# Loads with the field as outermost dimension, a second tile of x, and layer 0's rows spread over the partitions

### What does this kernel compute?

```python
# F = 32 fields, D = 64, layer sizes (128, 128), batch 512, all float32
def _cin(x, weights, biases):                 # x: [512, 32, 64]
    hidden, finals = x, []
    for i, (w, b) in enumerate(zip(weights, biases)):
        size = w.shape[0]
        z = einsum('bhd,bfd->bhfd', hidden, x).reshape(B, hidden.shape[1] * F, D)
        y = relu(einsum('bcd,oc->bod', z, w) + b[None, :, None])
        if i != n_layers - 1:
            hidden, direct = y[:, :size // 2, :], y[:, size // 2:, :]
        else:
            direct = y
        finals.append(direct)
    return concatenate(finals, axis=1).sum(-1)   # [512, 192]
```

### What was edited?

The loads of `rot` and `x4` change the order of their dimensions: the field is outermost and the rotation k inside it, so that partition 32k + f becomes partition 4f + k. `x4` then no longer has the order that the split for layer 1 needs, so a second load brings x in the old order into a tile of its own, `xr` (256 KB per block more), which `xz` reads. The load of `x4` is issued ahead of the four of `rot`, without the wait for `xz`. Layer 0's output rows are reordered by the weights' columns: hidden rows stand on even partitions, so that each hidden copy reads 16 rows at a distance of eight partitions, and the direct rows on odd ones. ScalarE's sums of layer 0 therefore run over all 128 partitions, and write what they copy to a tile `unused`. The zeros of one weight tile come from the host, not from a memset.

```diff
--- before.py
+++ after.py
@@ -107,7 +107,9 @@
         pick = sb("pick", [P, UNITS, P], F32R)
         bias0, bias1 = sb("bias0", [P, 1]), sb("bias1", [P, 1])
-        x4 = sb("x4", [P, 2, C])
+        x4, xr = sb("x4", [P, 2, C]), sb("xr", [P, 2, C])
         rot = sb("rot", [P, 2, 4, C])
         rot16 = sb("rot16", [P, 2, C])
@@ -120,7 +122,10 @@
         bh, bl = sb("bh", [P, B_RING, 2, C], F32R), sb("bl", [P, B_RING, 2, C], F32R)
         ah, al = sb("ah", [P, A_RING, 2, C], F32R), sb("al", [P, A_RING, 2, C], F32R)
         y0r, y1r = sb("y0r", [P, C]), sb("y1r", [P, C])
+        unused = sb("unused", [P, C])
         hid8 = sb("hid8", [P, HID_RING, QUARTERS, C])
         sums0, sums1 = sb("sums0", [P, N // D]), sb("sums1", [P, N // D])
@@ -211,14 +216,16 @@
                 def load_rot(j, s_in=s_rot_in[n % 2]):
-                    rows = bass.AP(x_rows.tensor, x_rows.offset + KK * j * N, [[N, KK], [N, F], [1, N]])
+                    rows = bass.AP(x_rows.tensor, x_rows.offset + KK * j * N, [[N, F], [N, KK], [1, N]])
                     sp.dma_start(rot[:, n % 2, j, :], rows[:, :, cols]).then_inc(s_in, 16)
                 def load_x4():
+                    rows = bass.AP(x_rows.tensor, x_rows.offset, [[N, F], [0, KK], [1, N]])
+                    sp.dma_start(x4[:, n % 2, :], rows[:, :, cols]).then_inc(s_x4_in[n % 2], 16)
+                def load_rot16():
                     rows = bass.AP(x_rows.tensor, x_rows.offset, [[0, KK], [N, F], [1, N]])
-                    sp.dma_start(x4[:, n % 2, :], rows[:, :, cols]).then_inc(s_x4_in[n % 2], 16)
-                def load_rot16():
+                    sp.dma_start(xr[:, n % 2, :], rows[:, :, cols]).then_inc(s_rot16_in[n % 2], 16)
                     for row in (F, 3 * F):
                         sp.dma_start(rot16[row:row + F, n % 2, :],
                                      x_rows[16:16 + F, cols]).then_inc(s_rot16_in[n % 2], 16)
@@ -238,10 +245,10 @@
                     sp.wait_ge(s_square_used, n - 1)
                 else:
                     sp.wait_ge(s_square_low, splits0_done(n - 2, past))
+                load_x4()
                 for j in range(4):
                     load_rot(j)
                 sp.wait_ge(s_xz, n - 1 + past)
-                load_x4()
                 load_rot16()
             def copy_hidden(n, past):
@@ -250,7 +257,7 @@
                 sp.wait_ge(s_relu0, n + 1 + past)
                 for q in range(QUARTERS):
                     s_in = (s_hid_a_in, s_hid_b_in)[q // 2][n % 2]
-                    copies = y0r[q * H:(q + 1) * H, :].unsqueeze(1).broadcast_to([H, G, C])
+                    copies = y0r[4 * (q % 2) + 2 * (q // 2):P:G, :].unsqueeze(1).broadcast_to([H, G, C])
                     sp.dma_start(hid8[:, n % HID_RING, q, :], copies).then_inc(s_in, 16)
             load(0, 0)
@@ -265,7 +272,7 @@
             def put_wr():
-                sp.wait_ge(s_zeros, 2)
+                sp.wait_ge(s_zeros, 1)
                 sp.wait_ge(s_wr_high, 1)
                 sp.wait_ge(s_wr_low, 1)
                 for row, w in ((F, wr_high), (F + 16, wr_low), (3 * F, wr_high), (3 * F + 16, wr_low)):
@@ -287,7 +294,7 @@
             blocks(sp, iteration)
             sp.wait_ge(s_sum0, SB * NB)
-            sp.dma_start(out[0:HID, :], sums0[HID:P, :]).then_inc(s_out, 16)
+            sp.dma_start(out[0:HID, :], sums0[1:P:2, :]).then_inc(s_out, 16)
             sp.wait_ge(s_sum1, NB)
             sp.dma_start(out[HID:HID + P, :], sums1[:, :]).then_inc(s_out, 16)
             sp.wait_ge(s_out, 32)
@@ -324,14 +331,12 @@
                                              rot[:, n % 2], ALU.mult), s_square, squares_done(n, past))
             def xz_products(n, past):
-                if n < SQUARES_DVE:
-                    pool.wait_ge(s_x4_in[n], 16)
-                pool.wait_ge(s_rot16_in[n % 2], landed(2, n, past))
+                pool.wait_ge(s_rot16_in[n % 2], landed(3, n, past))
                 if n >= 1:
                     pool.wait_ge(s_xz_low, n + past)
                 if 1 <= n <= NATIVE0:
                     pool.wait_ge(s_rest_used, n)
-                done(nc.gpsimd.tensor_tensor(xz[:, :], x4[:, n % 2, :], rot16[:, n % 2, :], ALU.mult),
+                done(nc.gpsimd.tensor_tensor(xz[:, :], xr[:, n % 2, :], rot16[:, n % 2, :], ALU.mult),
                      s_xz, n + 1 + past)
             def square_low(n, past):
@@ -381,8 +386,7 @@
         def _(act):
             act.dma_start(w0a, w0_near[0:512, :].rearrange("(j p) o -> p j o", p=P)).then_inc(s_w0_in, 16)
-            act.dma_start(w0b[:, 1:4, :], w0_far[128:512, :].rearrange("(j p) o -> p j o", p=P)).then_inc(s_w0_in, 16)
-            act.dma_start(w0b[F:P, 0, :], w0_far[F:P, :]).then_inc(s_w0_in, 16)
+            act.dma_start(w0b, w0_far[0:512, :].rearrange("(j p) o -> p j o", p=P)).then_inc(s_w0_in, 16)
             act.wait_ge(s_pick1, 2)
             nc.scalar.activation(pick[:, :, :].rearrange("p t o -> p (t o)"), picks, ACT.Copy).then_inc(s_pick, 1)
@@ -411,8 +415,8 @@
             def sum0(n, i, past):
                 act.wait_ge(s_relu0, n + 1 + past)
-                rows = y0r[HID:P, i * D:(i + 1) * D]
-                nc.scalar.activation(rows, rows, ACT.Copy, accum_out=sums0[HID:P, bass.ds(n * SB + i + SB * past, 1)]
+                nc.scalar.activation(unused[:, i * D:(i + 1) * D], y0r[:, i * D:(i + 1) * D], ACT.Copy,
+                                     accum_out=sums0[:, bass.ds(n * SB + i + SB * past, 1)]
                                      ).then_inc(s_sum0, 1)
             def relu1(b, past):
@@ -474,10 +478,7 @@
         def _(dve):
             nc.vector.memset(y1r[:, :], 0.0).then_inc(s_warm_zero, 1)
             nc.vector.memset(rot16[:, :, :], 1.0).then_inc(s_ones, 1)
-            nc.vector.memset(w0b[0:F, 0, :], 0.0).then_inc(s_zeros, 1)
             nc.vector.memset(wr[:, :].bitcast(F32), 0.0).then_inc(s_zeros, 1)
-            dve.wait_ge(s_zeros, 1)
             def first_squares(n, j):
                 dve.wait_ge(s_x4_in[n], 16)
@@ -489,7 +490,7 @@
                                         rot[:, n, j:j + 2], ALU.mult).then_inc(s_first_squares, 1)
             first_squares(0, 0)
-            dve.wait_ge(s_w0_in, 48)
+            dve.wait_ge(s_w0_in, 32)
             nc.vector.tensor_tensor(w0s[:, :, :], w0a, w0b, ALU.add).then_inc(s_w0_sum, 1)
             dve.wait_ge(s_wr_in, 32)
             nc.vector.tensor_tensor(rs[:, :], ra, rb, ALU.add).then_inc(s_wr_sum, 1)
@@ -692,11 +693,14 @@
     x = x.transpose(1, 0, 2).reshape(F_, B * D_)
     x_rows = np.ascontiguousarray(np.concatenate([x, x[:16]], axis=0))
-    w0 = np.asarray(L0_rec_w0).T.reshape(F_, F_, -1)
+    first = np.arange(64).reshape(2, 2, 16).transpose(2, 1, 0).reshape(-1)
+    order0 = np.stack([first, np.arange(64, 128)], axis=1).reshape(-1)
+    w0 = np.asarray(L0_rec_w0)[order0].T.reshape(F_, F_, -1)
     i = np.arange(F_)
     near = np.stack([w0[i, (i + k) % F_] for k in range(17)]).reshape(17 * F_, -1)
-    far = np.stack([w0[(i + k) % F_, i] for k in range(17)]).reshape(17 * F_, -1)
+    far = np.stack([w0[(i + k) % F_, i] if k else np.zeros_like(w0[i, i]) for k in range(17)]).reshape(17 * F_, -1)
+    four = np.arange(512).reshape(4, 4, 32).transpose(0, 2, 1).reshape(-1)
+    near[:512], far[:512] = near[four], far[four]
     w1 = np.asarray(L0_rec_w1).T.reshape(4, 16, 4, 8, -1).transpose(1, 3, 2, 0, 4).reshape(128, -1)
     arrays = {
@@ -704,7 +708,7 @@
         "w0_near": np.ascontiguousarray(near),
         "w0_far": np.ascontiguousarray(far),
         "w1_tiles": np.ascontiguousarray(w1),
-        "b0": np.ascontiguousarray(np.asarray(L0_rec_b0).reshape(-1, 1)),
+        "b0": np.ascontiguousarray(np.asarray(L0_rec_b0)[order0].reshape(-1, 1)),
         "b1": np.ascontiguousarray(np.asarray(L0_rec_b1).reshape(-1, 1)),
     }
     nc = bacc.Bacc("TRN2", target_bir_lowering=False, num_devices=1)
```

More of the change, by code:

```diff
@@ L212, in load_rot @@
                 def load_rot(j, s_in=s_rot_in[n % 2]):
-                    rows = bass.AP(x_rows.tensor, x_rows.offset + KK * j * N, [[N, KK], [N, F], [1, N]])
+                    rows = bass.AP(x_rows.tensor, x_rows.offset + KK * j * N, [[N, F], [N, KK], [1, N]])
                     sp.dma_start(rot[:, n % 2, j, :], rows[:, :, cols]).then_inc(s_in, 16)
                 def load_x4():
-                    rows = bass.AP(x_rows.tensor, x_rows.offset, [[0, KK], [N, F], [1, N]])
+                    rows = bass.AP(x_rows.tensor, x_rows.offset, [[N, F], [0, KK], [1, N]])
                     sp.dma_start(x4[:, n % 2, :], rows[:, :, cols]).then_inc(s_x4_in[n % 2], 16)
                 def load_rot16():
+                    rows = bass.AP(x_rows.tensor, x_rows.offset, [[0, KK], [N, F], [1, N]])
+                    sp.dma_start(xr[:, n % 2, :], rows[:, :, cols]).then_inc(s_rot16_in[n % 2], 16)
                     for row in (F, 3 * F):
```

### Where does the old version spend its time?

How to read it: one execution, slowest core, us unless ns; L and a number is a source line. 1 busy time by engine, 2 the same in 40 slices (tenths; PEclk the granted TensorE clock), 3 DMA queues, 4 the chain that set the end, 5 groups by cost and what they waited for, 6 DMA issues and landing times.

```text
span 1177.8 us, 15148 instructions
## 1 busy us (share of the span) xinstructions
PE 1065.0 (90%) x3843; PEld 731.5 (62%) x3843; DVE 962.7 (82%) x853; ACT 748.0 (64%) x1671; POOL 963.4 (82%) x386
## 2 busy tenths in 40 slices
PE   6479989999898998999999898999998998999998
PEld 2246666666666666666666666666665676666665
DVE  2557898888888888888889789888879888889888
ACT  1255676576676676676576576667667667667664
POOL 1177988888988888988888888888888898898872
PEclk8779999999999999999999999999999999999999
DMA  4454565554554555555565455455455455455542
GB/s 128 124 147 128 150 152 136 145 152 133 142 149 136 138 153 135 140 150 134 139 154 147 129 149 146 134 147 150 131 143 152 131 147 148 131 145 154 132 76 47
DMA packets 87395, 162.08 MB, mean 138 GB/s; under 512 B 7880, under 2 KB 9192, under 8 KB 87208
## 3 DMA queue, kind: packets, MB, share of 16 engines
q1 hardware_dynamic: 86296, 161.02, 52.4%
q10 hardware_dynamic: 1040, 0.51, 0.2%
HBM read 93.96 MB, written 0.39 MB: 80 GB/s over the span
## 4 chain that ended last, share of the span: by engine, by line
POOL 48%; issue 17%; SPq 15%; DMA 14%; DVE 3%; POOLq 1%; PE 0%; ACT 0%; ACTq 0%; DVEq 0%
POOL sql L339 18%; POOL rot L323 11%; DMA x<-x_rows 11%; POOL al L352 10%; SPq L215 8%; POOL xz L334 5%; POOL xzs L346 4%; SPq L254 2%; SPq L223 2%; SPq L219 2%; DMA hid<-y0r 2%; DVE bl L544 1%; DVE za L529 1%; DMA za<-w_far 1%; DMA rot<-x_rows 1%
## 5 line engine op out<-in xcount | busy, mean ns | idle before, releaser
L438 ACT ACTIVATE bh<-zb 128x1024 fp32r<-128x1024 f32 x256 | 261.4, 1021 | 368.9 <-DVE zb L538 365.5
L529 DVE TENSOR_TENSOR za<-xb,hid 128x1024 f32<-128x1024 f32 x256 | 311.3, 1216 | 151.8 <-DMA hid<-y0r 151.8
L339 POOL TENSOR_TENSOR sql<-rot,sqh 128x2048 fp32r<-128x2048 f32 x61 | 279.6, 4584 | 104.0 <-ACT sqh L393 104.0
L538 DVE TENSOR_TENSOR zb<-xb,hid 128x1024 f32<-128x1024 f32 x256 | 315.5, 1232 | 14.5 <-DVE bl L544 2.2
L544 DVE TENSOR_TENSOR bl<-zb,bh 128x1024 fp32r<-128x1024 f32 x256 | 312.7, 1221 | 14.7 <-ACT bh L438 13.9
L323 POOL TENSOR_TENSOR rot<-x,rot 128x2048 f32<-128x2048 f32 x62 | 285.7, 4608 | 35.8 <-DMA x<-x_rows 35.3
L649 PE MATMUL y<-za,w1n 128*128 128x512 f32 x640 | 300.6, 600 | 0.0
L352 POOL TENSOR_TENSOR al<-za,ah 128x1024 fp32r<-128x1024 f32 (+1 forms) x128 | 236.2, 1845 | 29.4 <-ACT ah L431 20.3
L629 PE MATMUL y<-bh,w1h 128*128 128x512 f32 x512 | 228.6, 447 | 0.0
L629 PE MATMUL y<-bh,w1l 128*128 128x512 f32 x512 | 203.9, 398 | 0.0
L649 PEld LDWEIGHTS y<-za,w1n 128*128 128x128 f32 x640 | 124.0, 194 | 106.8 <-issue 91.9
(11 more groups left out here) (48 smaller groups left out, 1133.1 us busy)
## 6 DMA issues: line engine op xcount, KB each, us to landing
rot<-x_rows SPq DMA_DIRECT2D x256, 256.0 KB
hid<-y0r SPq DMA_DIRECT2D x256, 256.0 KB, 7.0
x<-x_rows SPq DMA_DIRECT2D x64, 256.0 KB
rot<-x_rows SPq DMA_DIRECT2D x128, 64.0 KB, 8.2
za<-w_tiles SPq DMA_DIRECT2D x1, 1024.0 KB, 8.6
za<-w_near ACTq DMA_DIRECT2D x1, 256.0 KB, 3.0
out<-sums SPq DMA_DIRECT2D x1, 256.0 KB, 2.0
za<-w_far ACTq DMA_DIRECT2D x1, 192.0 KB, 4.2
```

Of the source, the lines that this page charges most:

```text
L339: done(nc.gpsimd.tensor_tensor(sql[:, n % SQ_RING], rot[:, n % 2], sqh[:, n % SQ_RING], ALU.subtract), s_square_low, splits0_done(n, past))
L438: nc.scalar.activation(bh[:, unit(b, v) % B_RING], zb_of(b, v), ACT.Copy).then_inc(s_b_high, 1)
L529: nc.vector.tensor_tensor(za[:, u % Z_RING], fields, hid8[:, b % HID_RING, 0:2, :], ALU.mult).then_inc(s_a, 1)
L538: nc.vector.tensor_tensor(zb_of(b, v), fields, hid8[:, b % HID_RING, 2:4, :], ALU.mult).then_inc(s_b, 1)
```

### How fast was the old version?

| | before |
|---|---|
| time, median of 3 runs | 1179.16 us (1177.87 to 1180.94) |
| time of the profiled execution | 1179.82 us |
| span of the profiled execution | 1177.8 us |
| TensorE (PE) busy | 1065.0 us, 90% |
| VectorE (DVE) busy | 962.7 us, 82% |
| GpSimd (POOL) busy | 963.4 us, 82% |
| ScalarE (ACT) busy | 748.0 us, 64% |
| mean granted TensorE clock | 0.97 |
| packets of the SyncE queue | 52.4% of 16 engines' span, 161.02 MB |

### What was predicted before the run?

The prediction took four saturated DMA engines as the steady-state bound. Of TensorE's 113 us idle in 1,178 us, it set aside about 29 and expected about 47 of the other 84 back: 1,132 us, range 1,100 to 1,160.

### What happened to the run time?

New time over old: 0.891, so faster.

| | before | after |
|---|---|---|
| time, median of 4 runs each | 1178.76 us (1177.87 to 1180.94) | 1050.32 us (1049.68 to 1051.24) |
| span of the profiled execution | 1177.8 us | 1049.2 us |
| TensorE busy / idle | 1065.0 / 112.8 us | 1029.1 / 20.1 us |
| first `square` on GpSimd starts at | 56.30 us | 33.57 us |
| one block (first to last `square`, 61 steps) | 17.51 us | 15.77 us |

The kernel became faster: ratio 0.891, 95% interval 0.889 to 0.892. By stage, the start gave 22.7 us (the first `square`), and 61 steps of 1.74 us gave 106.1 us; the end, from the last `square`, kept its length (53.6 and 53.8 us). Together that is the 128.6 us of the span.

What follows compares the result with a forecast made beforehand.

Steps and rivals of the forecast that it cites:

- The main cause: In the steady state, loads with outermost dimension 4 fill four of sixteen DMA engines: share 0.26 at 99 GB/s.
- The block before: DMA per 512-column block: loads 13.2 us plus hidden copies 4.6 us, together 17.8 us, against an 18.4 us block period.
- The spread rows and the added load: Layer 0's spread rows keep their sizes, nothing added to compute; `xr` adds 0.26 MB to block loads taking 4.3 us.
- The prediction's way to be slower: 99 GB/s limits reading rows from HBM; the added 0.26 MB costs 2.6 us per block, 1,345 us; slower 0.03.
- what comes back: Somewhat over half of TensorE's 84 us idle outside the first two slices returns: about 47 us.
- the next limits: After DMA leaves the critical path, GpSimd and VectorE limit the kernel, so only part of TensorE's idle time returns.

### Why was the prediction right in its mechanism and wrong in its size?

1. **The main cause, as predicted.** The prediction read a DMA share of 0.26 at 99 GB/s in the kernel before as four of sixteen engines, filled by loads with 4 as outermost dimension. That is the cause of the measured gain: with loads of the same rows to the same partitions, changed only by unused rows that make the outermost dimension 4, the changed kernel took 1,392 us; without those rows, with 128 outermost, 1,050 us, which is the time of the change itself. The Trainium skill says so in "DMA: Bandwidth & Descriptors", in the section "Why a DMA increments its semaphore by 16 and not by 1": a transfer uses the largest count up to 16 that divides the slowest dimension, not counting dimensions of 1, of both access patterns. The traces agree: a share of 0.26 in stretches of loads with 4 outermost, 0.90 from 552 to 554 us in loads with 32 and 1.01 from 546 to 548 us in copies with 16. SyncE took up to 4.4 us to issue one load of `rot` before and at most 0.6 us after (from 400 to 800 us).

2. **The block before: near in number, in part by luck.** 17.8 us of DMA a block were put against 18.4 us from the span; the measured block was 17.51 us. The sum took 4.6 us for the hidden copies (1.05 MB at 227 GB/s), with the loads standing still meanwhile. Three stretches of the kernel before, around the one in which 227 GB/s were read (the last two columns are the DMA share and GB/s):

```profile
608.00:610.00 2.00, 2.00 (x6) 0.89 (x5) 2.00 (x2) 1.98 (x6) 2.00 (x1) 1.00 0.86 165
610.00:612.00 2.00, 2.00 (x8) 1.15 (x7) 1.97 (x4) 1.93 (x5) 2.00 (x1) 1.00 0.95 201
...
614.00:616.00 2.00, 2.00 (x11) 1.63 (x10) 1.59 (x2) 1.16 (x4) 1.91 (x1) 1.00 0.66 160
```

   In these 8 us 1.51 MB moved, so at least 0.46 MB of loads went beside the 1.05 MB of copies. By themselves the copies are slower than 227 GB/s: with the rows back on contiguous partitions and the loads changed, copies with no load beside them moved 103, 174 and 202 GB/s in three stretches of 2 us. A term that was too short and an overlap that was left out made up for each other. After the change the queue stands empty part of each block (a DMA share of 0.00 in 550 to 552 us), and VectorE waits for no hidden copy between 400 and 800 us (54.8 us before), so DMA did leave the path.

3. **The spread rows and the added load: no cost, as predicted.** The prediction gave the spread rows no term, and counted `xr` among loads on sixteen engines at an estimated 396 GB/s. With the rows back on contiguous partitions the changed kernel took 1,052 us, the same. The changed loads moved 280 GB/s from 552 to 554 us, and `xr` still runs on a quarter of the engines (a share of 0.29), some 2.6 us a block at 99 GB/s; but GpSimd's `xz`, which reads it, waited for no load between 400 and 800 us. The prediction's way to be slower, that 99 GB/s is a limit of reading rows from HBM, falls with the 280 GB/s.

4. **The step that failed: what comes back.** The prediction took TensorE's busy 1,065 us as fixed, left out its 29 us of idle in the first two slices, and gave back "somewhat over half" of the other 84 us of idle, 47 us, because GpSimd waited 104.0 us for `sqh` and TensorE 80.0 us for `al`, and GpSimd and VectorE would be the next limits. The measured gain is 128.4 us, and the next limits are TensorE and GpSimd, side by side (point 5). Of the span, 92.7 us came from TensorE's idle time (112.8 to 20.1) and 35.9 us from its busy time (1,065.0 to 1,029.1, the same 3,843 matmuls).
   - The waits between the compute engines were not limits of their own. Without the filled engines GpSimd's wait for `sqh` fell to 11.3 us and TensorE's for `al` to 2.4; with 4 outermost again they rose to 289.7 and 145.8 us.
   - The start, which the prediction left out, gave 22.7 us: in the first 60 us the DMA share is 0.76 at 221 GB/s in place of 0.42 at 125, and the first `square` starts at 33.57 us in place of 56.30. It is the same limit: with 4 outermost in the changed kernel the first `square` starts at 61.33 us, with 128 at 33.13.
   - Busy time was not a fixed amount. Part of it was the clock: nine times between 342 and 1,050 us the granted clock of the kernel before fell from 1.00 to about 0.50, each time after TensorE had idled while the DMA share stood at 0.26, as here (the first pair of numbers behind the length is TensorE's busy time and its matmuls, the last three are clock, DMA share and GB/s):

```profile
568.00:570.00 2.00, 0.31 (x2) 0.00 (x0) 1.90 (x3) 0.00 (x0) 2.00 (x2) 1.00 0.26 99
570.00:572.00 2.00, 0.97 (x2) 0.83 (x3) 2.00 (x3) 1.36 (x2) 2.00 (x2) 0.70 0.26 100
572.00:574.00 2.00, 2.00 (x6) 1.56 (x5) 1.97 (x2) 2.00 (x2) 0.22 (x1) 0.50 0.43 143
```

     After the change no stretch past 100 us with matmuls in it was under 1.00. The 26 stretches of 2 us under 1.00 before have a mean clock of 0.705, so this is worth about 52 x 0.295 = 15 us of TensorE's time (an estimate). How the rest of the 35.9 us divides is not shown.

5. **What would have come nearer to the size.** The block after is set by the next engines' work in a block. GpSimd's, from its five groups between 400 and 800 us after the change (count, busy us, mean ns, idle):

```profile
L330 POOL TENSOR_TENSOR rot<-x,rot 128x2048 f32<-128x2048 f32 x26 | 121.0, 4653 | 0.0
L344 POOL TENSOR_TENSOR sql<-rot,sqh 128x2048 fp32r<-128x2048 f32 x26 | 119.5, 4598 | 2.4 <-ACT sqh L397 2.2
L357 POOL TENSOR_TENSOR al<-za,ah 128x512 fp32r<-128x512 f32 (+1 forms) x51 | 94.3, 1848 | 4.0 <-POOL xzs L351 3.3 <-ACT ah L435 0.6
L339 POOL TENSOR_TENSOR xz<-xr,rot 128x512 f32<-128x512 f32 x26 | 33.8, 1298 | 0.0
L351 POOL TENSOR_TENSOR xzs<-xz,xzs 64x512 fp32r<-64x512 f32 x25 | 32.1, 1284 | 3.6
```

   With `al` twice, 4,653 + 4,598 + 2 x 1,848 + 1,298 + 1,284 = 15,529 ns; the same groups before sum to 15,483. TensorE is busy without a gap after the change (180.00 us for 686 matmuls from 580 to 760 us), 60 matmuls a block at 262 ns, 15.7 us. So TensorE and GpSimd end up side by side: with three matmuls of each block taken away, 0.69 us of TensorE, the block fell only 0.15 us (1,040 us). Rows of before hold both: GpSimd's 15.5 us say 17.5 - 15.5 = 2.0 us in 61 steps, 122 us; TensorE's 60 matmuls at the 267 ns that one took before (169.07 us for 633 from 580 to 760 us) say 16.0 us, so 1.5 us and 91 us. The steady state gave 106.1 us, between the two; the 22.7 us of the start come on top.

### What carries over to other kernels?

A DMA share that stands at 4/16 for long stretches while the issuing queue waits inside its issues can be a transfer confined by its outermost dimension; put a larger one outermost (16, 32 and 128 filled the engines here), even if the partition order has to change for it. Size the gain of removing a limit by the next engine's work in one block (mean ns times count), not by a part of the idle time seen. For TensorE, whose records overlap, take busy time over matmuls: 262 ns here, where most groups have a mean of about 390. Waits between engines that lag behind a common limit vanish with it, and so do the slow stretches of the clock behind them and the same limit's share of the start. Cutting a transfer into pieces was no substitute here, since each piece costs an issue: with each load cut into four the kernel took 1,208 us.

### What did the runs show of the hardware that was not expected?

- A load of 64 KB cost SyncE 0.49 us to issue where 16 followed each other (7.80 us); cut so, the loads of `rot` and `x4` of one block took 9.5 us to issue, the changed ones, five of 256 KB, 3.4 us, and the kernel took 1,208 us.
- Hidden copies that read 16 neighbouring partitions moved 103 GB/s with the engines' share at 0.94 in the first 2 us of a block's copies; those that read every eighth partition 286 GB/s at 1.01. The Trainium skill, "SBUF — State Buffer", section "Door 1: The DMA port swizzle", has 104 GB/s for partitions 0 to 15, which reach 4 of 16 ports. The 103 GB/s agree with it; the 4 us behind them, with copies of several groups of 16 rows issued, moved 174 and 202 GB/s. Here the faster copies were worth nothing in time (1,050 us against 1,052).
- Those fast copies with the loads of before made the kernel slower, 1,238 us against 1,180; the cause stays open.
- In the changed kernel with 4 outermost again, TensorE was busy 0.48 of 2 us from 590 to 592 us and was granted 0.50, the 1.2 GHz level, from 594 to 596. The work behind that wait for a load ran at the lower clock, as it did nine times in the kernel before; mean clocks were 0.923 in that run, 0.97 before and 0.99 after the change.
